# Experts: the back half of a chunk in the steps of the next chunk's front, with two slot buffers; first attention: transposes evicted ahead of a single split

## The diff under test

In the attention `turned_out` of batch b + 3 moves from the head of the next step to the place ahead of the splits of batch b + 2. Queries and keys share one stack; one cast makes both high parts, one subtraction both low parts, and `double` copies each pair of parts to its second place.

In the experts the chunk loops become one loop of 42 steps. Step i runs the front of batch i (turning the choice of batch i - 1 with h of batch i, one eviction for both) and a part of the back of the chunk whose first batch is nine steps older: first matrices in two steps, second matrices in two, two batches of turn-back and hand-back in each of four. `slots` has two buffers, each holding first what is sent and later what is given; the mask has room for 16 batches, h and its modulation rows for four. Turn-back has two PSUM banks where it had four, the second matrices four where they had eight. Slots are ordered by set and then expert, so the copies out of the second matrices write eight neighbouring values at a time.

```diff
-    qstack = [sb(f"qstack{i}", [P, TT * H, 4, HD], F16) for i in range(2)]
-    kstack = [sb(f"kstack{i}", [P, TT * H, 4, HD], F16) for i in range(2)]
+    stack = [sb(f"stack{i}", [P, 2, TT * H, 4, HD], F16) for i in range(2)]
...
-            def twice(i):
-                return qkn[:, i, :, :].rearrange("p t (h d) -> p (t h) d", d=HD).unsqueeze(2).broadcast_to([P, TT * H, 2, HD])
+            def part(p, i):
+                return stack[p][:, :, :, i, :].rearrange("p k h d -> p (k h) d")
+
+            def normed():
+                return qkn[:, :, :, :].rearrange("p k t (h d) -> p (k t h) d", d=HD)
 
             def split_high(n, p):
 
...
                 wait(dve, kstack_psum, n - 1)
                 wait(dve, qstack_psum, n - 1)
 
-                nc.vector.tensor_copy(qstack[p][:, :, 0:4:2, :], twice(0))
-                nc.vector.tensor_copy(kstack[p][:, :, 0:2, :], twice(1)).then_inc(hi_done, 1)
+                nc.vector.tensor_copy(part(p, 0), normed()).then_inc(hi_done, 1)
 
             def split_low(n, p):
                 dve.wait_ge(hi_done, n + 1)
-                nc.vector.tensor_tensor(qstack[p][:, :, 1:4:2, :], twice(0), qstack[p][:, :, 0:4:2, :], ALU.subtract)
-                nc.vector.tensor_tensor(kstack[p][:, :, 2:4, :], twice(1), kstack[p][:, :, 0:2, :], ALU.subtract).then_inc(stacks_done, 1)
+                nc.vector.tensor_tensor(part(p, 1), normed(), part(p, 0), ALU.subtract).then_inc(lo_done, 1)
+
+            def double(n, p):
+
+                dve.wait_ge(lo_done, n + 1)
+                nc.vector.tensor_copy(stack[p][:, 1, :, 2:4, :], stack[p][:, 1, :, 0:2, :])
+                nc.vector.tensor_copy(stack[p][:, 0, :, 3:1:-1, :], stack[p][:, 0, :, 0:2, :]).then_inc(stacks_done, 1)
 
...
-                if next_:
-                    turned_out(b + 2, p)
                 if ahead:
                     stats_1(b + 3)
...
                 if next_:
                     scale(b + 2)
                     gate_sums(b + 2)
+                if ahead:
+                    turned_out(b + 3, 1 - p)
+                if next_:
                     split_high(b + 2, p)
                     split_low(b + 2, p)
+                    double(b + 2, p)
...
-HB = 8
+HB = 4
...
+    B_HT, B_TAKEN = bank[0][:, 0:T], bank[0][:, T:2 * T]
+    B_SCORE, B_OUT = bank[1][:, 0:T], bank[1][:, T:2 * T]
+    B_TURN, B_SLOTS = bank[2:4], bank[4:8]
...
+    LAG = CB_ + 1
+    STEPS = B + LAG + 1
...
+
+    def back(i):
+
+        u = i - LAG
+        return divmod(u, CB_) if 0 <= u < B else (None, None)
...
-            def turn(c, j):
-
-                wait(pe, h_done, count(c, j + 1))
-                wait(pe, hT_done, count(c, j))
-                for t in range(TT):
-                    last = nc.tensor.transpose(bank[0][:, t * P:(t + 1) * P], h[j % HB][:, t, :], ident[:, :])
+            def turn(i):
+
+                wait(pe, turned_done, i)
+                if front(i - 1):
+                    wait(pe, takenT_done, i)
+                    for t in range(TT):
+                        last = nc.tensor.transpose(B_TAKEN[:, t * P:(t + 1) * P], takenT[:, (i - 1) % (2 * CB_), t * P:(t + 1) * P],
+                                                   ident[:, :])
+                if front(i):
+                    wait(pe, h_done, i + 1)
+                    for t in range(TT):
+                        last = nc.tensor.transpose(B_HT[:, t * P:(t + 1) * P], h[i % HB][:, t, :], ident[:, :])
                 last.then_inc(turned, 1)
 
...
-            def turn_back(c, q):
-
-                if q == 0:
-                    wait(pe, given_dve, c * ROUNDS + ROUNDS)
-                    wait(pe, given_act, c * ROUNDS + ROUNDS)
-                if q >= 4:
-                    wait(pe, (givenT_dve, givenT_act)[q % 2], c * (TB_ // 2) + (q // 2 - 1))
+            def turn_back(m, q):
+
+                if q < 2:
+                    wait(pe, inner_done, (m + 1) * ROUNDS)
+                    wait(pe, given_dve, (m + 1) * ROUNDS)
+                    wait(pe, given_act, (m + 1) * ROUNDS)
+                else:
+                    wait(pe, (givenT_dve, givenT_act)[q % 2], m * (TB_ // 2) + q // 2)
                 for g in range(TG):
-                    last = nc.tensor.transpose(bank[q % 4][:, g * P:(g + 1) * P], given[:, q * TG + g, :], ident[:, :])
+                    last = nc.tensor.transpose(B_TURN[q % 2][:, g * P:(g + 1) * P], given[m % 2][:, q * TG + g, :], ident[:, :])
                 last.then_inc(turned_back, 1)
 
...
-            def chunk(c):
-
-                for k in range(CB_ + 3):
-                    if k < CB_:
-                        turn(c, k)
-                    if 0 <= k - 1 < CB_:
-                        score(c, k - 1)
-                    if 0 <= k - 2 < CB_:
-                        turn_taken(c, k - 2)
-                    if 0 <= k - 3:
-                        send(c, k - 3)
-                for r in range(ROUNDS):
-                    first_matrices(c, r)
-                for r in range(ROUNDS):
-                    second_matrices(c, r)
-                for q in range(4):
-                    turn_back(c, q)
-                for q in range(0, TB_, 2):
-                    hand_back(c, q)
-                    hand_back(c, q + 1)
-                    if q + 4 < TB_:
-                        turn_back(c, q + 4)
-                        turn_back(c, q + 5)
-
-
-            chunk(0)
-            with pe.Fori(1, NCHUNK - 1) as c:
-                chunk(c)
-            chunk(NCHUNK - 1)
-
+            for i in range(STEPS):
+                m, s = back(i)
+                before, at = back(i - 1)
+                if i <= B:
+                    turn(i)
+                if at in QUARTERS:
+                    hand_back(before, 2 * (at - 4) + 1, min(i, B))
+                if s in (0, 1):
+                    first_matrices(m, 2 * s)
+                    first_matrices(m, 2 * s + 1)
+                if s in (2, 3):
+                    second_matrices(m, 2 * (s - 2), min(i - 1, B))
+                if s in QUARTERS:
+                    turn_back(m, 4 * (s - 4))
+                    turn_back(m, 4 * (s - 4) + 1)
+                if front(i):
+                    score(i)
+                if front(i - 1):
+                    send(i)
+                if s in (2, 3):
+                    second_matrices(m, 2 * (s - 2) + 1, min(i, B))
+                if s in QUARTERS:
+                    turn_back(m, 4 * (s - 4) + 2)
+                    turn_back(m, 4 * (s - 4) + 3)
+                    hand_back(m, 2 * (s - 4), min(i + 1, B))
+
+        def results_out(eng, copy, done, m, r, s0):
+
+            wait(eng, given_psum, m * ROUNDS + (r + 1))
...
             for s in (s0, s0 + 1):
-                slots = slice(r * EB * NS_ + s, (r + 1) * EB * NS_, NS_)
-                last = copy(given[:, :, slots].rearrange("p g e -> p e g"), given_banks(r)[s].rearrange("p (e g) -> p e g", g=CG))
+                slot = s * NE + r * EB
+                last = copy(given[m % 2][:, :, slot:slot + EB], B_SLOTS[s].rearrange("p (e g) -> p g e", g=CG))
             last.then_inc(done, 1)
...
+            def front_out(i):
+                wait(act, turned, i + 1)
+
+                wait(act, logits_psum, i - 1)
+                wait(act, sent_psum, i - 2)
+                part = slice(0 if front(i) else T, 2 * T if front(i - 1) else T)
+                nc.scalar.copy(hT_taken[i % 2][:, part], bank[0][:, part]).then_inc(turned_done, 1)
+
+            def sent_out(n):
+                wait(act, sent_psum, n + 1)
+
+                wait(act, turned_back, (n // CB_ - 1) * TB_)
+                by_group = psum[:, 4 * 512:8 * 512].rearrange("p (g n) -> p n g", g=TG)
+                for t in range(TT):
+                    g0 = (n % CB_ * TT + t) * TG
+                    last = nc.scalar.copy(sent[n // CB_ % 2][:, :, g0:g0 + TG], by_group[:, t * SLOTS:(t + 1) * SLOTS, :])
+                last.then_inc(sent_done, 1)
+
...
+            for i in range(STEPS):
+                m, s = back(i)
+                before, at = back(i - 1)
+                if at in QUARTERS:
+                    gate(before, 2 * (at - 4) + 1)
+                if s in (0, 1):
+                    add_bias(m, 2 * s)
+                    add_bias(m, 2 * s + 1)
+                if s in (2, 3):
+                    results_out(dve, nc.vector.tensor_copy, given_dve, m, 2 * (s - 2), 0)
+                if s in QUARTERS:
+                    turned_out(dve, nc.vector.tensor_copy, givenT_dve, m, 4 * (s - 4))
+                if front(i + 2):
+                    modulate(i + 2)
+                if front(i):
+                    choose(i)
+                if s in QUARTERS:
+                    turned_out(dve, nc.vector.tensor_copy, givenT_dve, m, 4 * (s - 4) + 2)
+                    gate(m, 2 * (s - 4))
+                if front(i + 3):
+                    centre(i + 3)
+                if s in (2, 3):
```

(192 more changed lines are left out.)

203 lines of the change are left out of this document (66 added, 137 removed).

## What the kernel has to compute

```python
# first attention (h: layer-normed and modulated x)
x_norm = _layernorm(h, gamma, beta)
q, k = _l2_normalize(heads(x_norm @ w_q)), _l2_normalize(heads(x_norm @ w_k))
v = heads(h @ w_v)
resonance = 0.5 + 0.5 * jnp.tanh((einsum('bhqd,bhkd->bhqk', q, k) - 0.27) * 15.0)
gate_q = 0.25 + 0.75 * sigmoid(einsum('bhtd,d->bht', q, g_q))   # gate_k alike
fused = einsum('bhqk,bhkd->bhqd', resonance * gate_q[..., :, None] * gate_k[..., None, :], v)
x = x + ga * (fused @ w_o + b_o)
# experts (h: layer-normed and modulated x; groups of 32 tokens, 32 experts x 4 sets = 128 slots)
logits = einsum('bgtd,des->bgtes', grouped, controller) + tie
perm = (logits == max(logits, axis=-3)).astype(x.dtype)   # one token of the group for each slot
dispatched = einsum('bgtd,bgtes->bgesd', grouped, perm)
inner = relu(einsum('bgesd,desf->bgesf', dispatched, f1) + bias)
out = einsum('bgesd,bgtes->bgtd', einsum('bgesf,esfd->bgesd', inner, f2), perm)
x = x + gb * out
```

## The kernel as it stood

| what | value |
|---|---|
| median of 3 runs | 1460.92 us (1458.93 to 1463.24) |
| the profiled execution: its own time / its span | 1462.04 us / 1460.0 us |
| PE (TensorE matmul) busy | 1246.1 us, 85% |
| DVE (VectorE) busy | 1090.6 us, 75% |
| ACT (ScalarE) busy | 949.6 us, 65% |
| POOL (GpSimd) busy | 526.1 us, 36% |
| mean granted TensorE clock | 0.916 of full speed |

### Its profile

One profiled execution on the slowest core, in us unless ns is written; L12 is line 12 of the kernel. 1 busy time (PEld: TensorE's weight loads), 2 busy tenths in 40 slices (PEclk: granted clock), 3 DMA queues, 4 the chain that ended last, 5 costly groups with the idle time before them and its releaser, 6 DMA issues. The chain is left out here.

```text
span 1460.0 us, 39907 instructions
## 1 busy us (share of the span) xinstructions
PE 1246.1 (85%) x13658; PEld 845.9 (58%) x13658; DVE 1090.6 (75%) x2971; ACT 949.6 (65%) x1308; POOL 526.1 (36%) x739
## 2 busy tenths in 40 slices
PE   2588888888885787787769999999937999999998
PEld 1345555555543667575635555555515877777776
DVE  2789999999965565655679999999746677777763
ACT  0388888888882534444428888888845666676675
POOL 1233333333321021211223333333304665565553
PEclk7699999999997797878769999999968999999999
DMA  3411111111001110100020000000000000000000
GB/s 81 149 35 34 32 32 32 32 32 32 25 9 47 29 36 11 45 3 16 2 91 17 12 14 14 14 11 14 12 3 1 8 15 7 14 14 14 7 15 23
DMA packets 44749, 37.82 MB, mean 26 GB/s; under 512 B 5008, under 2 KB 43472, under 8 KB 44144
## 3 DMA queue, kind: packets, MB, share of 16 engines
q1 hardware_dynamic: 44656, 36.56, 8.7%
HBM read 32.21 MB, written 4.34 MB: 25 GB/s over the span
## 5 line engine op out<-in xcount | busy, mean ns | idle before, releaser
L1960 ACT ACTIVATE a_probs<-psum_all 128x1024 f32<-128x1024 f32 x256 | 248.0, 1022 | 88.0 <-PE psum_all L1875 88.0
L474 ACT ACTIVATE probs<-psum_all,biases 128x1024 f32<-128x1024 f32 x256 | 270.9, 1113 | 45.8 <-PE psum_all L385 45.0
L2348 PE MATMUL psum_all<-ffn_hi,weights_r 128*128 128x512 f32 x704 | 286.5, 407 | 9.9 <-POOL ffn_lo L2308 5.7
L2348 PE MATMUL psum_all<-ffn_lo,weights_r 128*128 128x512 f32 x704 | 280.4, 398 | 0.0
L2308 POOL TENSOR_TENSOR ffn_lo<-ffn_full,ffn_hi 128x512 fp32r<-128x512 f32 x144 | 189.6, 1325 | 128.2 <-ACT ffn_hi L2433 87.6
L2348 PEld LDWEIGHTS psum_all<-ffn_hi,weights_r 128*128 128x128 f32 x704 | 133.6, 190 | 51.4 <-DVE ffn_full L2563 9.2
L2348 PEld LDWEIGHTS psum_all<-ffn_lo,weights_r 128*128 128x128 f32 x704 | 134.1, 190 | 28.6
L398 PE MATMUL psum_all<-probs,vpad 128*32 128x257 f32 x2048 | 140.4, 392 | 0.3 <-ACT probs L474 0.3
L1889 PE MATMUL psum_all<-a_probs,vpad 128*32 128x256 f32 x2048 | 137.0, 385 | 0.1
L2445 ACT ACTIVATE ffn_full<-psum_all,scales 128x512 f32<-128x512 f32 x128 | 88.2, 689 | 71.6 <-PE psum_all L2348 71.3
L2308 DVE TENSOR_TENSOR ffn_lo<-ffn_full,ffn_hi 128x512 fp32r<-128x512 f32 x64 | 55.0, 859 | 81.9 <-ACT ffn_hi L2448 81.9
(11 more groups left out here) (222 smaller groups left out, 2752.9 us busy)
## 6 DMA issues: line engine op xcount, KB each, us to landing
a_mod_gate<-modulation_table SPq DMA_DIRECT2D x64, 128.0 KB, 2.9
a_mod_norm<-modulation_table SPq DMA_DIRECT2D x32, 128.0 KB, 3.0
X<-in_x SPq DMA_DIRECT2D x32, 128.0 KB, 2.8
f<-in_f SPq DMA_DIRECT2D x2, 2048.0 KB, 10.1
e_mod_norm<-modulation_table SPq DMA_DIRECT2D x32, 128.0 KB, 2.9
out<-X SPq DMA_DIRECT2D x16, 256.0 KB, 2.3
e_gates<-modulation_table SPq DMA_DIRECT2D x32, 64.0 KB, 2.7
weights<-in_h SPq DMA_DIRECT2D x2, 1024.0 KB, 8.0
```

Source lines behind the costliest of these rows:

```text
L474: nc.scalar.activation(probs[:, c % 4, :, :, 0:T].rearrange("p r k q -> p (r k) q"), SC[c % 2].rearrange("p (a q) -> p a q", q=T), ACT.Tan ...
L1960: nc.scalar.activation(probs[:, c % 4, :, :, :].rearrange("p r k q -> p (r k q)"), SC[c % 2], ACT.Exp, scale=float(np.float32(1.0) / np.sq ...
L2348: ins = nc.tensor.matmul(dst, weights[:, w0:w0 + P], part[layer][:, k, :], start=first and i == 0, stop=last and i == len(parts) - 1)
```

## Timing with the edit

Change in run time: -3.1%.

The kernel takes 1414.09 us, median of four runs (1409.03 to 1420.73), beside 1459.93 us before (1458.87 to 1463.24): a ratio of 0.9685, 95% interval 0.9641 to 0.9729.

The account below looks back on a forecast made before the run. Attention was bound by a TensorE-VectorE wait loop, then by full VectorE; in the experts no engine was full, with TensorE's 50.9 us a chunk the floor. 1460.9 - 26 - 41 = 1394 us, range 1366 to 1428 us.

Parts of the forecast that it names:

- The sum's two terms: Attention: 26 us off from evictions ahead of the splits; experts: 41 us off from laying chunk halves into each other.
- The splits change little: Attention: two casts and two subtractions become one of each plus two half-precision copies of the same size.
- the 26 us: Attention: 0.85 us a step over 31 steps, with evictions ahead of the splits closing both engines' waits.
- The experts' term: Experts: overlapping one chunk's back with the next's front saves 46 us, less about 5 us, leaving 41 us.
- lets three of the four chunks approach that: Experts: three overlapped chunks fall from 66.1 us toward TensorE's 50.9 us, 15.2 us each, 46 us in all.
- the floor: Experts: TensorE's busy time scaled to a chunk, 50.9 us, which three of four chunks were to approach.
- the 5 us taken off: Experts: allowance for the front's serial loop per batch and the output turn-back's two banks instead of four.
- The feared serial loop: Experts: back work queues between turning and choosing; combined step 10.5 us, 24 take 252 not 198 us, about 1494 us; slower: 0.06.

## Afterwards

### Why the prediction held in the sum and missed in the experts

The kernel went from 1459.93 to 1414.09 us, 46 us, where 67 us were forecast (1394 us, in a range of 1366 to 1428 us). The sum's two terms came out very differently, one too low and one far too high.

**The main cause of the gain is the attention, 31.5 us.** The prediction took 26 us: the eviction of xnT stood behind four splits, TensorE waited 1.35 us for it and VectorE 1.05 us for what TensorE made of it, and with the evictions first a step could lose up to 1.05 us; 0.85 us a step over 31 steps. With the attention's part alone the kernel took 1430.74 us, 31.5 us less than the kernel before beside it (1462.24 us). The mechanism was right: in the kernel after, TensorE's waits for xnT are down from 44.2 us in 31 steps to 1.4 us in two, VectorE's for the values from 35.5 to 3.0 us, and a step takes 11.35 us in the mean where it took 12.155 us. That is 0.81 us a step, 25 us in all; the first three steps gained 1.2 to 1.8 us each, so that the experts begin 29.3 us earlier with the attention's part alone. That the term's size came out near is in part luck, as the move and the split show.

**"The splits change little" was the step that failed in this term.** With the evictions moved and the four splits kept the kernel took 1439.5 us, so the move is worth 22.7 us, less than the 26 us, and the merged split 8.8 us, where the prediction put it at nothing. The prediction held the two half-precision copies for no cheaper than what they replace. They take 0.29 us each where the second cast took 0.42 us and the second subtraction 0.68 us, the whole split 1.67 us for 2.08 us; and with the waits gone VectorE is so full that this counts: with the move alone it was busy for 268.2 of 280 us (100 to 380 us of the trace).

**The experts' term failed: 41 us forecast, 18 us measured, and most of the 18 us came from something the prediction left out.** It read that three of four chunks would fall from 66.1 us toward TensorE's busy time of 50.9 us, 46 us in all, less about 5 us for the front's serial loop and the fewer banks of the turn-back. It did not price the new order of the slots, though the diff has it. With only that order and the attention's part, and the chunks one after the other, the kernel took 1419.61 us, 11 us below the attention's part alone. With the whole change but the old order it took 1440.27 us: the overlap then loses 10 us in the stage. On top of the new order the overlap was worth 5 us in the profiles (265.3 to 260.2 us) and cannot be told from zero in the times.

The order works through the copies out of the second matrices: their innermost write step was 512 bytes, and now eight values lie side by side, so a copy takes 0.69 us for 1.24 us on VectorE and 0.59 us for 1.29 us on ScalarE. Since the overlapped form gives the second matrices four PSUM banks, where they alternated between two sets of four, matrices and copies take turns and each copy's length is on the path: with the old order TensorE's pause ahead of a third round of second matrices is 1.64 us, with the new one 0.54 us. The same order is worth 26.5 us there (286.7 to 260.2 us), not 11 us; 10 us of it are TensorE's own busy time (220.7 to 210.7 us), at a mean clock of 0.82 for 0.76. The bank sets by themselves were not tried. The Trainium skill, page "SBUF — State Buffer", section "Specifications (TRN2)", has 16-byte lines in SBUF that want at least two hits each for full bandwidth. The trace agrees in direction: a value alone in its line cost about twice a value among neighbours.

**The step that failed in the experts' term is "lets three of the four chunks approach that". TensorE's busy time came out as read, but the chunks stayed above it, because TensorE still waits in them.** Over 23 of the 24 overlapped steps the floor is 23/24 of 3 x 50.9 us, 146.3 us. TensorE was busy for 146.3 us there, but these steps took 166.0 us: 19.7 us of it idle, where the 5 us taken off were all that the prediction set aside. That is about 15 of the 23 us by which the term fell short; the other 8 us lie in the rest of the stage and were not separated. The middle chunk took 55.1 us with 5.9 us idle, of which 3.6 us are four pauses for the evictions of the four PSUM banks that the second matrices and the sending of tokens now share. No run gave the two separate banks, so what the sharing costs in all stays open.

**The clock is a second cost, and the floor already held it.** The 50.9 us were scaled from a window with a mean granted clock of 0.80 (a whole chunk before, 515.80 to 581.90 us, holds 52.0 us, so the scaling was 1 us low). In the kernel after it is 0.84 over the 23 steps; in the two steps that hold the second matrices it falls to 0.50 (1.2 GHz), a round of 64 matmuls takes 3.69 us for 2.01 us, and these two steps take 21.3 us of the middle chunk. With idle transposes in those steps the clock stayed at 1.00, and the 23 steps took 149.3 us for 166.0 us (460.99 to 610.28 us, beside 460.08 to 626.12 us without): TensorE was busy for 132.6 us, the idle transposes included, and idle for 16.7 us. So holding the clock up was worth 17 us in these steps, 13.8 us of it busy time, and most of the waiting stayed. That 149.3 us lies close to the forecast's 146.3 us is luck: a lower busy time and the waits that the forecast left out add up to it. The whole kernel gained only 9 us from the idle transposes (1405.24 us), as its last chunk got 6.2 us slower and took part of it back.

The Trainium skill, page "TensorE: Matmul & The Clock Gate", section "What's actually happening", says that a monitor sets the array's clock to one of two rates by how busy TensorE has been. The rows agree on the two rates: stretches here stand at 1.00 and at 0.50. Ahead of the fall TensorE was busy for 3.26 of 5.00 us, at full clock, with pauses for the evictions of the shared banks; at 0.50 it was busy for 5.60 of 5.70 us and the clock did not rise there. Whether the pauses or the small matmuls of the second matrices bring it down is open: the idle transposes both fill pauses and add work of the whole array.

**The feared serial loop** (turn, evict, score and choose in turn on three engines, 10.5 us a step, 1494 us) did not come to that. Six of the middle chunk's eight steps take 4.8 to 6.1 us; only the two with the second matrices reach 9.7 and 11.6 us (10.1 and 13.4 us in the other two chunks), and with the clock held up they take 8.7 and 9.0 us.

### What to carry to other kernels

Before laying one stage into another, look at the granted clock of the stretch whose busy time is to be the floor, and at each bank set that the two stages come to share: the busy time can come out as forecast, as it did here, and the waits for a shared set come on top of it. Price every line of a diff, the plain relayouts too: here the order of an index was worth more than the overlap around it. Where two engines wait for each other once a step, moving the instructions that end the wait ahead of work that nobody waits for closes both waits; here trimming the engine that was full then paid as well (what the trim pays without the move was not run).

### What the runs showed of the hardware that was not expected

- Idle transposes were worth their time: 24 a chunk held the clock at 1.00 and made the middle chunk 4.5 us shorter (50.65 for 55.13 us). In the last chunk, where the clock was already at half, eight ahead of each round did not raise it: 0.52 over 23 us in which TensorE was busy for 20.89 us.
- Reading PSUM at a step of 256 bytes (the copies after) took 686 and 589 ns for 512 values, no longer than the turned-back rows' copies that read straight through (688 and 586 ns). Only the write's step mattered.
- The layout and the overlap do not add up: the order of the slots is worth 11.3 us with the chunks one after the other and 26.5 us with them overlapped.
